# The second expert stage: result scale and offset of a token tile split over three engines

### What is the reference?

```python
gates = jax.nn.softmax(logits, axis=1)
scores = jnp.max(gates, axis=1)
idx = jnp.argmax(gates, axis=1)
h = jnp.einsum('nc,ech->neh', x, W1) + b1[None]
h = jnp.take_along_axis(h, idx[:, None, None], axis=1)[:, 0, :]
h = jax.nn.gelu(h, approximate=False)
o = jnp.einsum('nh,ehc->nec', h, W2) + b2[None]
o = jnp.take_along_axis(o, idx[:, None, None], axis=1)[:, 0, :]
o = o * scores[:, None]
...
x = x + jnp.tanh(g_ffn[1]) * o          # o of the layer-normed x
```

### What was edited?

The scale of a token is stored divided by 64, and b2 is multiplied by 64 once, at the start of the stage on VectorE. ScalarE makes b2 x scale of tile s-1 in step s, ahead of the gelu of tile s, for which it now keeps expert numbers in registers; GpSimd adds the token row to it. VectorE then makes `y_rows` from the result tile in one operation, result x scale + `y_offset`, with the token numbers cast ahead of its wait for the result.

```diff
-            ch.mark(v.tensor_scalar(self.zrow[p][:, :, SCALE], self.sum[:], self.g["gate"][:, 3:4], None, ALU.mult))
+            ch.mark(v.tensor_scalar(self.zrow[p][:, :, SCALE], self.sum[:], self.g["gate"][:, 3:4], 1.0 / WSCALE, ALU.mult, ALU.mult))
...
     def pool_step(self, pool, s, q):
+        i, p = s - 1, (q - 1) % 2
+        if within(i, self.tiles):
+            pool.wait_ge(self.b2_scaled, i + 1)
+            pool.tensor_tensor(self.yb[p][:], self.yb[p][:], self.tokens[(q - 1) % self.NZ][:, 0:C], ALU.add).then_inc(self.offset_ready, 1)
...
+        if layer == 1:
+            experts.ahead()
+        i, p = s - 1, (q - 1) % 2
+        if within(i, self.tiles) and layer == 1:
+            e = experts.of(-1)
+            y = (q - 1) % self.NY
+            act.wait_ge(self.y_out, count(i - 1))
+            act.wait_ge(self.tokens_landed[y], (i - y) * (16 // self.NZ) + 16)
+            act.activation(self.yb[p][:], g["b2"][:, ds(e * C, C)], ACT.Copy, scale=self.tokens[y][:, SCALE - TOKEN:SCALE - TOKEN + 1]).then_inc(self.b2_scaled, 1)
...
             v.wait_ge(self.stored[y], count((i - y) * (16 // self.NY)))
-            v.wait_ge(self.y_out, count(i - 1))
-            v.wait_ge(self.tokens_landed[y], (i - y) * (16 // self.NZ) + 16)
+            v.wait_ge(self.offset_ready, i + 1)
+            v.tensor_copy(self.number[y][:], token[:, NUMBER - TOKEN:NUMBER - TOKEN + 1])
             v.wait_ge(self.y_done, i + 1)
-            v.scalar_tensor_tensor(self.yb[p][:], self.Y[p], 1.0 / WSCALE, g["b2"][:, ds(e * C, C)], ALU.mult, ALU.add).then_inc(self.y_biased, 1)
-            v.tensor_copy(self.number[y][:], token[:, NUMBER - TOKEN:NUMBER - TOKEN + 1])
-            v.wait_ge(self.y_biased, i + 1)
-            v.scalar_tensor_tensor(self.ys[y][:], self.yb[p][:], token[:, SCALE - TOKEN:SCALE - TOKEN + 1], token[:, 0:C], ALU.mult, ALU.add).then_inc(self.y_out, 1)
+            v.scalar_tensor_tensor(self.ys[y][:], self.Y[p], token[:, SCALE - TOKEN:SCALE - TOKEN + 1], self.yb[p][:], ALU.mult, ALU.add).then_inc(self.y_out, 1)
...
             def _(act):
-                over_tiles(act, lambda s, q, filling: ex.act_step(act, s, q, filling), ROUTED1)
+                experts = ex.experts_on(act)
+                act.wait_ge(ex.scaled, 1)
+                over_tiles(act, lambda s, q, filling: ex.act_step(act, experts, s, q, filling), ROUTED1, experts)
...
             def _(v):
                 experts = ex.experts_on(v)
+                v.tensor_scalar(g["b2"][:], g["b2"][:], WSCALE, None, ALU.mult).then_inc(ex.scaled, 1)
```

More of the change, by code:

```diff
@@ L930, in tile_step @@
                 def tile_step(s, q, filling):
-                    ex.act_step(act, s, q, filling)
+                    ex.act_step(act, None, s, q, filling)
                 def tile(s):
@@ L1551, in __init__ @@
         if layer == 1:
+            self.offset_ready, self.b2_scaled, self.scaled = sem("offset_ready"), sem("b2_scaled"), sem("scaled")
             self.tokens = [sb(f"token_rows{p}", [P, W1 - TOKEN]) for p in range(NZ)]
-            self.yb = [sb(f"y_biased{p}", [P, C]) for p in range(2)]
+            self.yb = [sb(f"y_offset{p}", [P, C]) for p in range(2)]
             self.number = [sb(f"token_numbers{p}", [P, 1], I32) for p in range(NY)]
             self.tokens_landed = [sem(f"tokens_landed{p}") for p in range(NZ)]
-            self.biased, self.y_biased = sem("biased"), sem("y_biased")
+            self.biased = sem("biased")
         self.GU, self.HT, self.Y = firsts, turned, results
@@ L1630, in pe_step, with act_step @@
             ins.then_inc(self.y_done, 1)
-    def act_step(self, act, s, q, filling):
+    def act_step(self, act, experts, s, q, filling):
         layer, F, g = self.layer, self.F, self.g
@@ L1692, in vector_step @@
         if within(i, self.tiles) and layer == 1:
-            e = experts.of(-2)
             y = (q - 2) % self.NY
```

### What does the profiler show before the change?

One profiled execution on the slowest core, in us unless ns is written; L12 is line 12 of the kernel. 1 busy time (PEld: TensorE's weight loads), 2 busy tenths in 40 slices (PEclk: granted clock), 3 DMA queues, 4 the chain that ended last, 5 costly groups with the idle time before them and its releaser, 6 DMA issues. The chain is left out here.

```text
span 1189.8 us, 29445 instructions
## 1 busy us (share of the span) xinstructions
PE 1035.9 (87%) x7991; PEld 813.2 (68%) x7992; DVE 739.5 (62%) x2369; ACT 575.3 (48%) x1315; POOL 448.4 (38%) x549
## 2 busy tenths in 40 slices
PE   2899999999999988999999999938788887189996
PEld 1687777777777876677777777736676676056664
DVE  4567777887777746544444443335888886446665
ACT  3567666566666645444454544313444444033332
POOL 2455666566666442100000000035677774212222
PEclk9899999999999979999999999968989998589999
DMA  4113221122211122554444443235533331444441
GB/s 139 33 53 98 84 64 59 62 70 82 86 61 46 44 90 77 139 124 126 128 127 126 128 115 82 73 112 200 170 112 122 115 109 54 112 105 107 110 111 51
DMA packets 153539, 116.28 MB, mean 98 GB/s; under 512 B 87695, under 2 KB 141249, under 8 KB 153218
## 3 DMA queue, kind: packets, MB, share of 16 engines
q1 hardware_dynamic: 112658, 57.98, 18.2%
q10 hardware_dynamic: 30240, 28.11, 7.8%
q0 software_dynamic: 10576, 29.41, 7.4%
HBM read 51.82 MB, written 45.92 MB: 82 GB/s over the span
## 5 line engine op out<-in xcount | busy, mean ns | idle before, releaser
L1308 PE MATMUL a_out<-a_v_ones,a_probs 128*128 128x65 f32 x1024 | 142.0, 283 | 0.0
L1308 PEld LDWEIGHTS a_out<-a_v_ones,a_probs 128*128 128x128 f32 x1024 | 128.2, 197 | 14.9 <-issue 14.9
L524 POOL DMA_INDIRECT z_rows<-r_z_halves,r_slot_idx x96 | 95.7, 997 | 73.6 <-issue 31.4
L1832 POOL IOTA a_first_numbers<- 128x2 int32 x1 | 0.1, 130 | 298.6 <-POOLq L71 298.6
L876 ACT ACTIVATE a_probs<-a_scores,a_latent_bias,a_k_scales 128x256 f32<-128x256 f32 x128 | 65.4, 561 | 97.2 <-PE a_scores L1294 73.6
L1608 PE MATMUL a_front<-w_high,e_z_cols 128*128 (+1 forms) x416 | 88.7, 315 | 2.6 <-DMA e_z_cols<-z_rows 1.6
L1628 PE MATMUL a_out<-w_high,e_hidden_high 128*128 (+3 forms) x309 | 84.5, 274 | 2.4 <-DVE e_hidden_low L1689 1.8
L1608 PE MATMUL a_scores<-w_high,e_z_cols 128*128 (+1 forms) x408 | 85.9, 312 | 0.8 <-DMA e_z_cols<-z_rows 0.8
L1628 PE MATMUL a_out<-w_high,e_hidden_low 128*128 (+3 forms) x309 | 84.2, 272 | 0.0
L1592 POOL DMA_INDIRECT out_x<-e_y_rows,e_token_numbers x39 | 38.4, 984 | 121.3 <-DVE e_y_rows L1703 120.8
L1628 PE MATMUL a_out<-w_low,e_hidden_high 128*128 (+3 forms) x309 | 84.1, 272 | 0.0
(11 more groups left out here) (350 smaller groups left out, 3117.3 us busy)
## 6 DMA issues: line engine op xcount, KB each, us to landing
y_rows<-e_y_rows ACTq DMA_DIRECT2D x103, 128.0 KB
w_stage<-in_v ACTq DMA_DIRECT2D x64, 128.0 KB, 2.4
w_stage_first<-in_w SPq DMA_DIRECT2D x18, 352.0 KB
a_ctx_in<-in_ctx SPq DMA_DIRECT2D x32, 192.0 KB, 3.2
e_token_rows<-z_rows ACTq DMA_DIRECT2D x39, 129.0 KB, 2.2
residual<-in_x SPq DMA_DIRECT2D x16, 256.0 KB, 2.9
z_rows<-r_z_halves SPq DMA_DIRECT2D x16, 256.0 KB, 2.2
a_y_shared<-y_rows SPq DMA_DIRECT2D x16, 256.0 KB, 2.8
```

The lines of the kernel that those rows point to most:

```text
L524: pool.indirect_dma_start(self.rows, bass.IndirectOffsetOnAxis(ap=self.idx[p][:, k, t:t + 1], axis=0), self.zrow[p][:, t, :], None).then_i ...
L1308: ins = pe.matmul(O[t][:, h * (D + 1):(h + 1) * (D + 1)], pm[x][:, jt, t * P:(t + 1) * P], va[p][:, jt, h, :], start=i + x == 0, stop=i + ...
```

### What were the times without the change?

| what | value |
|---|---|
| time, median of 3 runs (range) | 1193.88 us (1191.26 to 1197.06) |
| the profiled execution: its time, its span | 1191.63 us, 1189.8 us |
| window 1100 to 1150 us of it: busy PE, DVE, ACT, POOL | 47.25, 31.00, 16.75, 14.67 us of 50 |
| granted TensorE clock in that window | 1.00 |
| `y_biased` L1700, VectorE, 39 times | 416 ns each |
| `token_numbers` L1701, VectorE, 39 times | 145 ns each |
| `y_rows` L1703, VectorE, 39 times | 485 ns each |
| ScalarE copy of 128x256 float32 in the first expert stage (L1666) | 385 ns each |
| GpSimd two-operand operation of 128x256 in the attention stage (L401) | 680 ns each |
| GpSimd scatter to the output L1592, 39 times | 984 ns each |

### What happened to the run time?

Faster: a run takes 1.1% less time than it did.

| | kernel before | kernel after |
|---|---|---|
| time, median (range), 7 runs each | 1192.2 us (1188.27 to 1197.06) | 1179.3 us (1176.32 to 1184.43) |
| ratio, 95% interval | | 0.9893 (0.9874 to 0.9912) |
| the profiled execution: its time, its span | 1191.63 us, 1189.8 us | 1176.32 us, 1174.5 us |
| DVE operation that makes `y_rows`, 39 times | 485 ns each | 474 ns each |
| ACT product `y_offset`, 39 times | none | 509 ns each |

A forecast was written before the change was run, and what follows sets the result against it. The VectorE and ScalarE loop was taken to bound each tile; its period falling from 3.44 to 3.26 us saves 7 us over 39, plus half a microsecond at the last tile: 1193.9 to 1187 us, 8 in 10 between 1182 and 1193.

The forecast's parts named there:

- What binds, and how much leaves the loop: Second expert stage: VectorE and ScalarE walk one loop per tile, 3.44 us; without y_biased some 0.33 us goes, leaving about 3.1.
- TensorE's floor: TensorE in the second expert stage: where nothing held it, 3.19 us from one first product to the next.
- jitter and the loop's turn: Allowance on the tile period in the second expert stage, putting the new period at 3.26 us.
- 39 x 0.18 = 7 us: Gain over the tiles of the second expert stage, period falling from 3.44 to 3.26 us: 7 us.
- half microsecond at the last tile: End of the second expert stage: half a microsecond saved at the last tile, beside the 7 us.
- The added work: ScalarE product, about 0.4 us, fits beside the 0.68 us bias on VectorE, where ScalarE waits anyway; off the loop.
- GpSimd: GpSimd sum adding the token row, second expert stage: about 0.7 us, with a whole tile of slack.
- The scaling of b2: Start of the stage: scaling the bias rows falls into the wait for the first transposed tokens; no size given.
- the forecast's way to the other side: ScalarE product delays gelu or GpSimd sum slows VectorE's reads: 0.4 us lost per tile, about 1198 us; slower by over 0.5%: 0.08.

### Why was the prediction right in its direction and too small?

**The main cause.** Before, a tile took as long as one walk round VectorE and ScalarE, 3.40 us, and TensorE waited for it. The change shortened that walk, mostly by the operation that left VectorE. With an operation of the same shape put back into the changed kernel, a tile took 3.38 us instead of 3.05, and the time was 0.9975 of the kernel before instead of 0.9893: 0.0082 of 1194 us, or 9.8 us of the 12.8, hang on that operation's time. Another 5.1 us came with it on VectorE (no wait between two operations, the cast ahead), and the added work, which alone beside the old operations cost 2.1 us, took that back: 9.8 + 5.1 - 2.1 = 12.8 us. These are differences between four kernels one after the other, so they add up of themselves; by the intervals each is uncertain by 2 to 4 us. The stretch from the first bias to the last, in one trace of each (131.49 us before, 133.09 with the added work alone, 128.46 with the operation put back, 117.94 after), gives much the same: 10.5 + 4.6 - 1.6 = 13.5 us.

**What binds, and how much leaves the loop: right.** The forecast had VectorE and ScalarE walk round one loop per tile, 0.33 us leaving it with the operation, and a loop of about 3.1 us after. The operation put back costs 0.33 us, and the loop after is 3.05 to 3.06 us.

**TensorE's floor: the step that failed.** The forecast took 3.19 us, from one first product of the kernel before to the next, as TensorE's pace "where nothing held it", added jitter and the loop's turn, and came to 3.26 us. TensorE was held in that stretch. The timeline of the kernel before shows it:

```profile
1082.25 0.28 PE L1628 MATMUL e_y<-v_high,e_hidden_high 128*128 x1 [0.18 <-DVE e_hidden_low L1689]
...
1084.71 0.69 DVE L1689 TENSOR_TENSOR e_hidden_low<-e_hidden_cols,e_hidden_high 128x512 f16<-128x512 f32 x1 [1.25 <-ACT e_hidden_high L1661]
...
1085.07 0.60 PE L1617 MATMUL e_hidden_cols<-ident,e_hidden 128*128 128x128 f32 x4
...
1085.64 0.28 PE L1628 MATMUL e_y<-v_high,e_hidden_high 128*128 x1
```

`hidden_low` ends at 1085.40, and the second product, which needs it, starts 0.24 us later. One tile earlier, where the row does name `hidden_low` as what TensorE waited for, the same distance is 1082.25 - 1082.00 = 0.25 (`hidden_low` of that tile ran from 1081.31 to 1082.00). So the 0.57 us from the transposes to the product are not their cost. The rows of the kernel after have:

```profile
1094.84 0.69 DVE L1703 TENSOR_TENSOR e_hidden_low<-e_hidden_cols,e_hidden_high 128x512 f16<-128x512 f32 x1 [1.31 <-ACT e_hidden_high L1675]
...
1095.56 0.60 PE L1622 MATMUL e_hidden_cols<-ident,e_hidden 128*128 128x128 f32 x4
...
1096.00 0.27 PE L1633 MATMUL e_y<-v_high,e_hidden_high 128*128 x1
```

Here the low half is done 0.47 us ahead, and the transposes take 1096.00 - 1095.56 = 0.44 us. With 0.44 for 0.57 the floor is 3.19 - 0.13 = 3.06 us, and TensorE then ran at 3.04 to 3.05, so that the 0.07 us for jitter and the turn were not needed either. The wait was not shown as idle time, because the bar of the last transpose (0.60 us for the four) covers it. The forecast's 39 x 0.18 = 7 us becomes, with 3.05, 39 x 0.39 = 15 us; the tiles at the start of the stage and at its end, which change less, leave 13.55 from the first bias to the last. Two smaller things stand in the forecast's sum: with its own half microsecond at the last tile it comes to 1193.9 - 7.5 = 1186.4 us, not 1187, and it started from 1193.9 us, 1.7 above the 1192.2 that seven runs of the kernel before gave.

The Trainium skill, "TensorE: Matmul & The Clock Gate", section "Back-to-back issue gap", gives a spacing of N / 2.4 + 2.5 ns at full clock for a matmul by itself, which is 215.8 ns for 512 columns and 109.2 for 256, and says that in a stream of weight loads and matmuls 512 columns take about 131 ns. The trace bears out the formula, in such a stream too, and not the 131 ns: at a granted clock of 1.00 six matmuls of 512 columns took 1.29 us, 215 ns each, and twelve of 256 took 1.31 us, 109 ns each. By the page's formula the six first and twelve second products come to an estimate of 2.61 us, and with the 0.44 us of the transposes to 3.05.

**The turn of the hardware loop: not foreseen.** The forecast allowed for it as a cost that stays. Before, every fourth tile took 3.55 us, 0.15 more than its neighbours; afterwards none did by more than 0.03. In the chain of waits of the kernel before, the turn stands between the operations on the result tile and the next bias (L1511 is the loop; DVEq is VectorE's sequencer):

```profile
1099.09 0.41 DVE e_y_biased L1700
1099.51 0.06 DVE e_token_numbers L1701
1099.63 0.06 DVEq L1511
1099.68 0.14 issue
...
1100.10 0.70 DVE e_act_out L1677
```

With the operation put back but no wait between the two, the turn stayed hidden (3.38 to 3.40 us in all tiles); with the old order and the added work it showed (3.60 against 3.45). A reading that would fit is that VectorE's sequencer can run ahead once it need not stop for `y_biased`. It is not shown: the wait and the cast's new place were not tried apart.

**The added work: right that it is nearly free, wrong that it is free.** The forecast had ScalarE's product fit beside the bias on VectorE, at no cost. The product took 0.51 us, not about 0.4, and starts up to 0.68 us after `y_rows`, so gelu starts 0.78 us after the bias instead of 0.72. In the kernel before, the added work alone made it 1196.04 us, 1.0018 of the kernel before (1.0001 to 1.0036). In the changed kernel it costs next to nothing in a tile, since TensorE needs the same 3.05 us: without product and sum (and so without b2) the kernel took 1178.79 us at 3.04 us a tile, with a third of the second product left out instead 1179.31 us at 3.05, and only with both 1175.29 us, in a single run, at 2.99.

**GpSimd: right.** The forecast gave its sum about 0.7 us and a whole tile of slack. It took 0.74 us, and the sum that ended at 1098.61 us was needed by the cast at 1101.55. The Trainium skill, "Perfetto Trace Analysis", section "Optimizing Scalar/DVE Operations", says that work may be moved off a saturated VectorE, and warns that GpSimd and VectorE share a read port, so that it may not help between those two. No such loss shows here: VectorE's `hidden_low`, beside which the sums run, took 691 ns with them and 692 without.

**The scaling of b2 and the last tile.** The forecast let the scaling fall into the wait for the first product. It took 1.23 us at 1036.78, and the first product came at 1040.42: right. The half microsecond that was to go at the last tile did not come; from the last bias to the end it is 13.18 us against 12.93. The added work took it back: without it that stretch was 12.20 us. At the end of the kernel after, ScalarE's cast of the last tile's hidden values (`hidden_high`) stands behind the product, and the product waits for `y_rows`:

```profile
1164.58 0.51 ACT L1660 ACTIVATE e_y_offset<-b_rows,e_token_rows 128x256 f32 x1 [1.37 <-DVE e_y_rows L1713]
1165.00 0.58 ACT L1675 ACTIVATE e_hidden_high<-e_hidden_cols 128x512 f16<-128x512 f32 x1
```

That cast starts 1165.00 - 1161.32 = 3.68 us after the last bias; before it was 1179.14 - 1176.87 = 2.27. A wait of this kind, ScalarE held up by the product, was the forecast's way to the other side, at 0.4 us in every tile; it shows here, once, where the added work as a whole costs about 1 us.

### What carries over to other kernels?

Before taking a stretch of another engine as its floor, look whether each of its starts follows a release by the distance at which it follows where it surely waits: 0.24 to 0.25 us behind the operation needed is a wait, also where overlapping matmuls hide it and no idle time is printed. Add up the floor from spacings inside uninterrupted runs of the same instructions instead. And when an operation leaves an engine's loop, count what goes with it: here the wait on its result and the old place of a small cast, not tried apart, were worth about 5 us beside the operation's 10. Look at the end of a stage by itself, too: an added operation that is free in the loop cost about 1 us there.

### What did the runs show that was not expected?

- Two limits met almost exactly: TensorE at 3.04 us a tile and the VectorE and ScalarE loop at 3.05. Relieving either alone left the tile at 3.04 and 3.05 us (1178.79 and 1179.31 us in all, against 1179.3); both together gave 2.99 us a tile.
- The loop's turn of 0.15 us on every fourth tile vanished without any change to the loop.
- Between two dependent VectorE operations with the cast between them, start to start took 0.45 us (1107.81 to 1108.26); without dependence, and with the cast in front, the same pair took 0.33 us and the cast 0.06.
